# Three of a layer's seven fp32 block products as three fp32r passes each, with VectorE's products gathered at the chunk starts

### What is the reference?

```python
e = stack([tbl_f[ids[:, f]] for f in range(40)], axis=1)      # (1024, 40, 16)
x = e
for k in (k0, k1, k2):        # (128,40,40), (128,128,40), (128,128,40)
    x = einsum('bhd,bmd,ohm->bod', x, e, k)
    outputs.append(sum(x, axis=-1))
h = concatenate([*outputs, dense_ctx], axis=1)                # (1024, 400)
h = maximum(h @ W_top1 + b_top1, 0)                           # 512
h = maximum(h @ W_top2 + b_top2, 0)                           # 256
y = h @ W_top3                                                # (1024, 1)
```

### What does the change do?

Blocks 0, 2 and 4 of layer 1 are split, from the third group on. ScalarE rounds the product to fp32r (`prodH`), VectorE subtracts that from the product (`prodL`), and TensorE makes three fp32r passes in place of one fp32 matmul; the weights are split once at the start. Products 1 to 6 stand at steps 1, 11 and 21, two at each and a subtraction ahead of them, before the first fold of the chunk; the product of the group after next stands at step 31. The sum buffers `acc` go from four to two. The dense context and its weights come as three stacked copies of 16 rows (at partitions 0, 32, 64), split so that one fp32r matmul of 80 rows gives their product; their load moves to the start. Some buffers stand in another order in SBUF.

```diff
@@ constants @@
-ACCS = 4
+ACCS = 2
...
-AHEAD_AT = 33
-PRODUCT_AT = [None, 3, 6, 13, 16, 23, 26]
-BLOCK_AT = [2, 8, 11, 18, 21, 28, 31]
+AHEAD_AT = 31
+PRODUCT_AT = [None, 1, 1, 11, 11, 21, 21]
+SPLIT = (0, 2, 4)
+EARLY = 2
+ROUND_AT = [None, 8, 18]
+ROUND_AHEAD_AT = 35
+REST_AT = [1, 11, 21]
+BLOCK_AT = [4, 7, 14, 17, 24, 27, 31]
@@ buffers @@
-        wide = sb("wide", [128, B + 512])
+        wide = sb("wide", [WIDE, B + 512], f32r)
         dense, w1d = wide[:, 0:B], wide[:, B:B + 512]
+        wS = sb("wS", [PR, len(SPLIT), 2, H], f32r)
+        prodH = sb("prodH", [PR, NG], f32r, align=LINE)
+        prodL = sb("prodL", [PR, NG], f32r, align=LINE)
@@ sync: one load at the start, in place of two in load_weights @@
+            sp.dma_start(wide_raw, wide_hbm).then_inc(wide_in, 16)
...
-                sp.dma_start(w1d[0:D, :], w1d_in).then_inc(tail_in, 16)
-                sp.dma_start(dense[0:D, :], dense_in).then_inc(tail_in, 16)
@@ vector @@
+            def product_rest(T, g, k):
+                T, g = group_at(T, g)
+                S = T * GROUPS + g
+                j = SPLIT[k]
+                dve.wait_ge(prod_high, len(SPLIT) * (S - EARLY) + k + 1)
+                dve.tensor_tensor(prodL[:, :], prod[:, j, :], prodH[:, :].bitcast(f32),
+                                  ALU.subtract).then_inc(prod_rest, 1)
...
+                if nxt and not late:
+                    for k in range(len(SPLIT)):
+                        others.append((REST_AT[k], lambda k=k: product_rest(T, g + 1, k)))
...
-            dve.memset(wide[:, :], 0.0).then_inc(wide_clear, 1)
+            dve.wait_ge(wS_high, 1)
+            for k, j in enumerate(SPLIT):
+                d = dve.tensor_tensor(wS[:, k, 1, :], w0[:, j, :], wS[:, k, 0, :].bitcast(f32),
+                                      ALU.subtract)
+            d.then_inc(wS_ready, 1)
+            dve.wait_ge(wide_high, 1)
+            for rows_, columns in ((slice(64, 64 + D), slice(0, B)),
+                                   (slice(32, 32 + D), slice(B, B + 512))):
+                part = wide[rows_, columns]
+                dve.tensor_tensor(part, wide_raw[rows_, columns], part.bitcast(f32),
+                                  ALU.subtract).then_inc(wide_ready, 1)
@@ scalar @@
+            for k, j in enumerate(SPLIT):
+                a = act.activation(wS[:, k, 0, :], w0[:, j, :], ACT.Copy)
+            a.then_inc(wS_high, 1)
+            act.wait_ge(wide_in, 16)
+            act.activation(wide[:, :], wide_raw, ACT.Copy).then_inc(wide_high, 1)
...
+            def round_product(T, g, k):
+                T, g = group_at(T, g)
+                S = T * GROUPS + g
+                n = len(SPLIT) * (S - EARLY) + k
+                act.wait_ge(prod_ready, BLOCKS * S + SPLIT[k] + 1)
+                if not isinstance(n, int) or n > 0:
+                    act.wait_ge(prod_used, BLOCKS * (S if k else S - 1) + SPLIT[k - 1] + 1)
+                act.activation(prodH[:, :], prod[:, SPLIT[k], :], ACT.Copy).then_inc(prod_high, 1)
...
+                    if not is_late(T, g):
+                        for k in range(1, len(SPLIT)):
+                            others.append((ROUND_AT[k], lambda k=k: round_product(T, g + 1, k)))
+                if nxt2:
+                    others.append((ROUND_AHEAD_AT, lambda: round_product(T, g + 2, 0)))
@@ tensor: add_block @@
-                pe.matmul(pX1[:, :], w0[:, j, :], prod[:, j, :], start=j == 0,
-                          stop=j == BLOCKS - 1).then_inc(prod_used, 1)
+                if j in SPLIT and not is_early(T, g):
+                    k = SPLIT.index(j)
+                    if is_tile(T, 0) and g == EARLY:
+                        pe.wait_ge(wS_ready, 1)
+                    pe.wait_ge(prod_rest, len(SPLIT) * (S - EARLY) + k + 1)
+                    pe.matmul(pX1[:, :], wS[:, k, 0, :], prodH[:, :], start=j == 0, stop=False)
+                    pe.matmul(pX1[:, :], wS[:, k, 1, :], prodH[:, :], start=False, stop=False)
+                    pe.matmul(pX1[:, :], wS[:, k, 0, :], prodL[:, :], start=False,
+                              stop=False).then_inc(prod_used, 1)
+                else:
+                    pe.matmul(pX1[:, :], w0[:, j, :], prod[:, j, :], start=j == 0,
+                              stop=j == BLOCKS - 1).then_inc(prod_used, 1)
```

More of the change, by code:

```diff
@@ L48 @@
 LINE = 512
+WIDE, WIDE_AT = 64 + D, 6144
 BESIDE = OUTPUTS * (len(PIECES) - 1)
-AHEAD_AT = 33
-PRODUCT_AT = [None, 3, 6, 13, 16, 23, 26]
-BLOCK_AT = [2, 8, 11, 18, 21, 28, 31]
+AHEAD_AT = 31
[6 more added lines that the diff above has]
+BLOCK_AT = [4, 7, 14, 17, 24, 27, 31]
 X_HIGH, X_LOW, SUM_Z1 = 34, 36, 38
@@ L78, with build @@
             + [66 + 4 * n for n in range(BESIDE - LATE - DENSE_FIRST)])
-def build(nc, ids, offs, table, ident_in, mask_in, k0a_in, k0b_in, k1_in, k2_in, w1_in, w1d_in,
-          b1_in, w2_in, b2_in, w3_in, dense_in, out):
+def build(nc, ids, offs, table, ident_in, mask_in, k0a_in, k0b_in, k1_in, k2_in, w1_in, wide_hbm,
+          b1_in, w2_in, b2_in, w3_in, out):
     f32, f32r, i32 = mybir.dt.float32, mybir.dt.float32r, mybir.dt.int32
@@ L91, in sem @@
             return ctx.enter_context(nc.semaphore(name))
[L93 to L96, removed]
         ident = sb("ident", [128, 128])
-        mask = sb("mask", [128, CHUNK_B])
         w0 = sb("w0", [PR, BLOCKS, H], align=LINE)
@@ L102, in build @@
         k2 = sb("k2", [H, M, H], align=LINE)
-        b1 = sb("b1", [128, 4])
-        b2 = sb("b2", [128, 2])
         w1 = sb("w1", [128, 3, 512])
         w2 = sb("w2", [128, 4, 256])
-        w3 = sb("w3", [128, 2])
         mixed = sb("mixed", [128, B])
@@ L112, in build @@
         y = mixed[96:97, 0:B]
-        wide = sb("wide", [128, B + 512])
+        wide = sb("wide", [WIDE, B + 512], f32r)
         dense, w1d = wide[:, 0:B], wide[:, B:B + 512]
-        eT = sb("eT", [128, 2, CHUNKS, M])
+        wS = sb("wS", [PR, len(SPLIT), 2, H], f32r)
+        prodH = sb("prodH", [PR, NG], f32r, align=LINE)
+        prodL = sb("prodL", [PR, NG], f32r, align=LINE)
         eRep = sb("eRep", [PR, 2, NG], align=LINE)
@@ L121, in build @@
         xL = sb("xL", [H, 2, NG], f32r, align=LINE)
-        scaled = sb("scaled", [128, ABANKS, BANK_M * H], align=LINE)
-        acc = sb("acc", [128, ACCS, BANK_M, H], align=LINE)
+        scaled = sb("scaled", [128, ABANKS, BANK_M * H])
+        acc = sb("acc", [128, ACCS, BANK_M, H])
         x2 = sb("x2", [128, 2, H], align=LINE)
@@ L131, in build @@
         h2 = sb("h2", [128, 2, PIECE])
+        idx_all = sb("idx_all", [128, ALL_GROUPS * FIELDS], i32)
+        rows = sb("rows", [128, 2, FIELDS, D])
+        eT = sb("eT", [128, 2, CHUNKS, M])
+        off = sb("off", [128, FIELDS], i32)
+        idx = sb("idx", [128, 2, FIELDS], i32)
+        mask = sb("mask", [128, CHUNK_B])
+        biases = sb("biases", [128, 8])
+        b1, b2, w3 = biases[:, 0:4], biases[:, 4:6], biases[:, 6:8]
         Gflat = G[:, :, :, :].rearrange("p a m b -> p (a m b)")
@@ L136, in build @@
         w0b = Gflat[0:PR, M * H:M * H + BLOCKS * H]
+        wide_raw = Gflat[0:WIDE, WIDE_AT:WIDE_AT + B + 512]
         def bank(name):
@@ L157, in build @@
         e_in = [sem("e_in0"), sem("e_in1")]
-        wide_clear = sem("wide_clear")
+        wide_in = sem("wide_in")
+        wide_high = sem("wide_high")
+        wide_ready = sem("wide_ready")
         rep_in = [sem("rep_in0"), sem("rep_in1")]
@@ L166, in build @@
         prod_used = sem("prod_used")
+        wS_high = sem("wS_high")
+        wS_ready = sem("wS_ready")
+        prod_high = sem("prod_high")
+        prod_rest = sem("prod_rest")
         xH_ready = sem("xH_ready")
@@ L217, in is_tile, with is_early @@
             return isinstance(T, int) and T == n
+        def is_early(T, g):
+            return is_tile(T, 0) and g < EARLY
         def is_late(T, g):
@@ L307, in load_weights @@
                 sp.dma_start(w1[:, :, :], w1_in).then_inc(tail_in, 16)
-                sp.wait_ge(wide_clear, 1)
-                sp.dma_start(w1d[0:D, :], w1d_in).then_inc(tail_in, 16)
                 sp.dma_start(w2[:, :, :], w2_in).then_inc(tail_in, 16)
-                sp.dma_start(dense[0:D, :], dense_in).then_inc(tail_in, 16)
             def tile(T):
@@ L331, in _ @@
             all_tiles(sp, tile)
-            sp.wait_ge(tail_in, 128)
+            sp.wait_ge(tail_in, 96)
             sp.wait_ge(mlp_act, OUTPUTS * len(PIECES))
@@ L509, in _ @@
             act.activation(k1H[:, :], k1raw, ACT.Copy).then_inc(k1_high, 1)
+            act.wait_ge(w0_ready, 1)
+            for k, j in enumerate(SPLIT):
[3 more added lines that the diff above has]
+            act.activation(wide[:, :], wide_raw, ACT.Copy).then_inc(wide_high, 1)
             def copy_eT(T, g):
@@ L553, in activate @@
                 if n == 0:
-                    act.wait_ge(tail_in, 128)
+                    act.wait_ge(tail_in, 96)
                 act.wait_ge(mlp_ps, n + 1)
@@ L562, in activate, with group @@
```

(20 more changed lines are left out.)

### Where does the old version spend its time?

How to read it: one execution, slowest core, us unless ns; L and a number is a source line. 1 busy time by engine, 2 the same in 40 slices (tenths; PEclk the granted TensorE clock), 3 DMA queues, 4 the chain that set the end, 5 groups by cost and what they waited for, 6 DMA issues and landing times.

```text
span 1334.4 us, 26009 instructions
## 1 busy us (share of the span) xinstructions
PE 1294.4 (97%) x5556; PEld 975.6 (73%) x5556; DVE 1118.1 (84%) x2982; ACT 810.1 (61%) x2805; POOL 1027.8 (77%) x867
## 2 busy tenths in 40 slices
PE   1899999999999999999999999999999999999998
PEld 1566777777777777777777777777777777777787
DVE  3599999888988899888898888988998888776663
ACT  1566666666666666666666666666666666555563
POOL 7898988887888888887887888888788887643451
PEclk9999999999999999999999999999999999999999
DMA  5363222222222222222222222212222221220000
GB/s 170 88 194 82 60 67 69 71 63 57 71 54 48 67 70 65 55 68 58 45 66 70 66 52 69 63 41 64 70 71 49 67 62 45 60 49 21 3 1 1
DMA packets 136320, 83.73 MB, mean 63 GB/s; under 512 B 94192, under 2 KB 104688, under 8 KB 135937
## 3 DMA queue, kind: packets, MB, share of 16 engines
q1 hardware_dynamic: 125952, 79.89, 21.5%
q0 software_dynamic: 10240, 2.64, 2.4%
HBM read 75.91 MB, written 3.94 MB: 60 GB/s over the span
## 4 chain that ended last, share of the span: by engine, by line
PE 86%; POOL 5%; DVE 3%; issue 2%; ACT 2%; DMA 1%; SPq 1%; POOLq 0%; ACTq 0%; DVEq 0%
PE Y L736 20%; PE Y L738 19%; PE Y L737 19%; PE pX L646 13%; PE pG L658 5%; PE pP L670 5%; POOL acc L373 3%; POOL rows L341 2%; DVE acc L459 2%; ACT scaled L577 2%; DVE prod L423 1%; PE pP L714 1%; POOL acc L369 1%; PE pG L670 1%; DMA prod<-e 0%
## 5 line engine op out<-in xcount | busy, mean ns | idle before, releaser
L577 ACT ACTIVATE scaled<-Y,eT 128x128 f32<-128x128 f32 x2560 | 729.0, 371 | 470.1 <-PE Y L738 465.7
L459 DVE SCALAR_TENSOR_TENSOR acc<-Y,eT,acc 128x128 f32<-128x128 f32 x2560 | 711.5, 342 | 157.3 <-PE Y L738 120.1
L736 PE MATMUL Y<-k1H,xH 128*128 128x512 f32 x1280 | 632.2, 494 | 3.7 <-DVE xL L429 1.5
L373 POOL TENSOR_TENSOR acc<-acc,scaled 128x512 f32<-128x512 f32 x384 | 506.7, 1319 | 69.8 <-ACT scaled L577 50.5
L738 PE MATMUL Y<-k1H,xL 128*128 128x512 f32 x1280 | 504.0, 394 | 0.0
L737 PE MATMUL Y<-k1L,xH 128*128 128x512 f32 x1280 | 502.1, 392 | 0.0
L341 POOL DMA_INDIRECT rows<-in_table,idx x300 | 302.6, 1009 | 49.0 <-issue 27.7
L736 PEld LDWEIGHTS Y<-k1H,xH 128*128 128x128 f32 x1280 | 241.7, 189 | 102.6 <-issue 44.8
L737 PEld LDWEIGHTS Y<-k1L,xH 128*128 128x128 f32 x1280 | 242.6, 190 | 84.3 <-issue 49.6
L369 POOL TENSOR_TENSOR acc<-scaled 128x512 f32<-128x512 f32 x128 | 178.7, 1396 | 153.3 <-ACT scaled L577 152.5
L738 PEld LDWEIGHTS Y<-k1H,xL 128*128 128x128 f32 x1280 | 240.5, 188 | 55.4
(11 more groups left out here) (63 smaller groups left out, 286.7 us busy)
## 6 DMA issues: line engine op xcount, KB each, us to landing
prod<-e SPq DMA_DIRECT2D x224, 240.0 KB
eRep<-e SPq DMA_DIRECT2D x32, 240.0 KB
rows<-in_table,idx POOLq DMA_INDIRECT x300
eBlk<-eT SPq DMA_DIRECT2D x256, 10.0 KB
e<-rows SPq DMA_DIRECT2D x192, 20.0 KB
G<-in_k SPq DMA_DIRECT2D x1, 2560.0 KB, 11.5
mixed<-e SPq DMA_DIRECT2D x64, 40.0 KB
k<-in_k SPq DMA_DIRECT2D x1, 2560.0 KB, 10.1
```

What stands on the lines that cost most here:

```text
L373: pool.tensor_tensor(total, total, scaled[:, i, :], ALU.add).then_inc(add_done, 1)
L459: dve.scalar_tensor_tensor(total, Y[s % RING][:, q * H:(q + 1) * H], eT[:, g % 2, c, m:m + 1], total, ALU.mult, ALU.add).then_inc(stt_done, 1)
L577: o = act.activation(scaled[:, a, q * H:(q + 1) * H], Y[s % RING][:, q * H:(q + 1) * H], ACT.Copy, scale=eT[:, g % 2, c, m:m + 1])
L736: pe.matmul(y_, xH[:, half, x], k1H[:, w], start=True, stop=False)
```

### How long did it take before?

| what | before |
|---|---|
| measured time, median of 3 | 1334.21 us (1334.05 to 1336.55) |
| profiled execution, its own time / span | 1336.31 us / 1334.4 us |
| TensorE (PE) matmuls busy | 1294.4 us, 97% |
| TensorE weight loads (PEld) busy | 975.6 us, 73% |
| VectorE (DVE) busy | 1118.1 us, 84% |
| GpSimd (POOL) busy | 1027.8 us, 77% |
| ScalarE (ACT) busy | 810.1 us, 61% |
| 360 to 520 us: PE / DVE / ACT / POOL busy | 159.94 / 144.15 / 102.45 / 132.75 us |
| granted TensorE clock in that stretch | 1.00 |

### What was expected?

TensorE was taken to bound the kernel from about 60 us to the tail. Savings of 16 us (split blocks) and about 5 us (dense products) gave about 1313 us; with about 1 us for the start and 3 us for stalls, 1317, range 1308 to 1332.

### Faster or slower?

Change in run time: +4.0%.

The changed kernel takes 1387.73 us (median of 6 runs) against 1335.03 us for the kernel before in the same comparison: a ratio of 1.0395, 95% interval 1.0383 to 1.0407. It is 53 us slower.

A forecast was written before the change was run, and what follows sets the result against it.

The forecast's parts named there:

- Three short passes save 0.18 us for each block: Split blocks on TensorE: three fast passes take 0.69 us against 0.87 us, 16 us over 90 blocks.
- The dense products save about 5 us: Last tile, bounded by TensorE: 20 dense-context products become one fast pass each, about 5 us less in all.
- The start costs about 1 us: Kernel start: one larger load and a rounding add about 1 us.
- Products that stand where GpSimd waits for ScalarE mostly run at the short duration and pay for the subtractions: VectorE: products averaging 1145 ns should mostly take about 0.68 us, covering three more subtractions per group, 2 us in 39.
- There is almost no slack behind the burst, and 3 us cover the stalls: Chunk start: bank free near 613.5 us, its reusing matmul at 613.66; 3 us allowed for such stalls.
- The way to a slower kernel that was named: Burst meets GpSimd's last add or gathers; TensorE waits 0.4 us in 90 to 120 chunks; near 1345 us; slower: 0.13.
- Two sum buffers in place of four: Sum buffers: two should rarely hold GpSimd, because the sum that frees one stands ahead of the new products.

### Why the prediction of 1317 us was wrong

The forecast was faster by 17 us; the kernel became 53 us slower (1387.7 against 1335.0 us). **The main cause is that the work gathered on VectorE at the start of each group's first chunk (block 0's subtraction and two products, the burst) runs into two of GpSimd's adds, and takes 3.99 us where the same three operations take 1.89 us in the third chunk, where no add holds them up; TensorE waits for it twice.** With those three operations replaced by reductions, which took 0.68 us each beside GpSimd's add and gather, and nothing else moved, the kernel took 1348.0 us: 40 of the 53 us.

- *Three short passes save 0.18 us for each block.* Right only where nothing waits: at block 4, most of the time, 0.70 us in place of 0.87 us, and from the second chunk's G matmul to the third's 10.02 us in place of 10.17. At block 0 the passes start late and hold TensorE for 0.80 us, at block 2 for 0.76 to 0.82 us. With the burst's operations replaced by reductions, groups away from the loop's edge were 0.1 us shorter on the mean than before the change, and not three times 0.18 us; block 0 still started 0.2 us late there and held TensorE for 0.80 us.
- *The dense products save about 5 us.* Borne out in size: across the last three groups, where those products stand, the lag behind the kernel before, by the first rounding of each group, fell from 55.9 to 51.6 us. That stretch holds split blocks too, so the 4.3 us are not theirs alone.
- *The start costs about 1 us.* The first rounding of a layer 1 sum came at 38.5 us in place of 38.1. In the five variants of the changed kernel it came between 37.1 and 38.3 us, so no such cost is shown.
- *Products that stand where GpSimd waits for ScalarE mostly run at the short duration and pay for the subtractions.* This is the step that failed. In the sum of busy time it held in good part: the mean product fell from 1145 to 933 ns from 360 to 1160 us, and over the whole run the products took 59 us less (256.8 to 197.7), against 75 us for the subtractions. In the first chunk GpSimd was not waiting: its last add of the chunk before ran from 606.40 to 607.70 us, held back by a gather that began at 605.44, and the burst began at 606.98. One window of the trace before, with a 0.68 us product in it, had been taken for all chunk starts. It lies at a group's fourth chunk, where the change puts no burst; GpSimd's last add (from 608.76 us, 1.29 us long) ended there before VectorE's sum did (from 609.18 us, 1.08 us long). At a first chunk the same trace has the add ending 0.45 us after the sum, where the change puts the subtraction (rows below).
- *There is almost no slack behind the burst, and 3 us cover the stalls.* The first half should have ruled the forecast: bursts of 1.9 us cost no wait for the fold away from the loop's edge, one of 3.99 us did. The stalls were 30.4 us in 640 us. The way to a slower kernel that was named, a collision with GpSimd's last add or its gathers, is what happened; it was given 0.4 us in 90 to 120 chunks and a small chance. Away from the edge it came in one chunk of four, at about 2 us a group, because two things hang on it: block 0, whose subtraction is the first operation of the burst (TensorE waited 0.65 us), and the first fold, which adds a PSUM bank into `acc` and frees it (0.6 to 0.9 us). By the distances between matmuls each of the two stops cost about 0.9 us.
- *Left out: the edge of the tile loop.* VectorE stands idle for 2.08 us there in the kernel before as well (8.3 us at four edges), but there the fold followed the sum at once, and TensorE did not wait. With the burst and the subtraction behind the idle time, TensorE waits about 2.5 us at each edge, and in four of the five edges from 360 to 1017 us its clock fell to 1.2 GHz around the wait's end for 3.4 us or more. With the halves left out and the bursts kept, only these edge waits remained, and the kernel took 1340.0 us.

A first chunk in the trace before, VectorE's sum and GpSimd's last add:

```profile
579.48 1.07 DVE L443 TENSOR_REDUCE x<-acc 128x128 f32<-128x512 f32 x1
```

```profile
579.70 1.30 POOL L373 TENSOR_TENSOR acc<-acc,scaled 128x512 f32<-128x512 f32 x1
```

The Trainium skill, page "SBUF — State Buffer", section "Who interferes with whom", says that a VectorE instruction with two SBUF inputs contends with a GpSimd instruction that reads SBUF, and that on trn2 a reduction never does. The trace agrees: 1.29 us for the subtraction beside an add, 0.68 us for a reduction beside one.

It takes the halves and the gathered products together. With all the halves kept and the products put back to their old, spread steps, the kernel took 1360.3 us, and with only the first chunk's two products put back 1367.0 us; with the gathered products kept and the halves left out it took 1340.0 us, as said.

Two sum buffers in place of four were no cost that the trace shows: in the waits from 360 to 1160 us the first add of a chunk waits for ScalarE (64.9 of its 65.3 us of idle time). With the halves left out, and the two buffers kept, groups away from the edge took 38.84 to 39.11 us, no longer than before.

What stays open is how to take the rest away. Giving block 0 three more steps (on top of the two products moved) ended the long edge waits and the low clock, but the time stayed at 1367.1 us. ScalarE's rounding of block 2 then waited 2.25 us a group for its product, and TensorE 0.8 us for the subtraction behind it. A variant with both losses removed was not run.

### What carries over to other kernels?

An operation's place is to be judged by what the other engine does at every one of the places, chunk by chunk, and not by one window: here one of the three bursts in a group ran into the adds, and it set the time. Work that is put ahead of the operation that frees a PSUM bank needs slack for its worst duration (2.18 us for a 0.68 us product), where between the folds the same stretch was absorbed. The idle time of an engine at a loop's edge, harmless in the trace before, is to be counted into the slack before work is placed right behind it.

### What did the runs show of the hardware?

A product that was started shortly ahead of a GpSimd add could lose to it. In the first chunk at 606.98 us the second product, by its own record in the trace, began at 608.79 us and took 2.18 us, though the add beside it began only at 609.11; a gather was running until then, and it took 1.23 us, where the third chunk's took 0.96. In the third chunk (628.29 us) the second product began after the gather had ended, ran at its short duration, and the add took the delay, 1.71 us in place of 1.30:

```profile
629.64 1.71 POOL L392 TENSOR_TENSOR acc<-scaled 128x512 f32<-128x512 f32 x1 [0.81 <-ACT scaled L637]
```

The trace before had it throughout: of 50 products that began in the last 0.45 us of a gather with an add less than 0.1 us behind the gather, 48 took 1.9 to 2.3 us. The 7 that began so with no add close behind took 0.7 us at most, so a gather by itself did not hold them.

A wait of TensorE of 2.5 to 2.8 us at the loop's edge brought a fall to the 1.2 GHz clock around its end in most cases but not in all (17 of 25, in the changed kernel and four variants, 340 to 1020 us): after 2.55 us at 690.35 us the stretch from 691.8 to 695.2 us had a clock of 0.51, while after 2.53 us at 853.92 us no low stretch followed. The Trainium skill, page "TensorE: Matmul & The Clock Gate", section "What's actually happening", has the clock at one of two levels by how busy the engine has been; the trace agrees: stretches without a change of the clock had 1.00 or, as here, 0.51.
